# A graph layer kernel: one cast moved a chunk ahead, a fifth buffer, split stores, another bias product, and zero products

## What was changed

In the build, ACT casts the high part of chunk n+1 before the middle part of chunk n. The parts have five buffers in place of four, taken in turn over both layers. The four chunks of the last tile of each layer are stored in two pieces, the high and middle parts after the middle cast and the low part after its own. The bias of the tokens is multiplied with the slice sums over all 128 rows (the loaded bias is repeated on every row), ahead of the token products, in place of a one-column sum, a copy of it on ACT and eight one-row products behind them. In five places TensorE multiplies zeros before it waits, once more at the start.

```diff
+def sends_of(n):
+    return 2 if n // CH % NT == NT - 1 else 1
+def sent_by(n):
+    return 16 * sum(sends_of(m) for m in range(n % BUF, n + 1, BUF))
...
+            def send_in_two(n):
...
+                sp.wait_ge(mid_ready, n + 1)
+                sp.dma_start(to[:, 2 * c:2 * c + 2, 0:2, :], parts[:, n % BUF, :, 0:2, :]).then_inc(part_sent[n % BUF], 16)
+                sp.wait_ge(lo_ready, n + 1)
+                sp.dma_start(to[:, 2 * c:2 * c + 2, 2, :], parts[:, n % BUF, :, 2, :]).then_inc(part_sent[n % BUF], 16)
...
             def hi(tile, c):
                 n = tile * CH + c
+                if n >= BUF:
+                    act.wait_ge(part_sent[n % BUF], sent_by(n - BUF))
                 act.wait_ge(chunk_mm, n + 1)
...
             def transform(j):
                 for c in range(CH):
-                    if j:
-                        act.wait_ge(part_sent[c], j * 16)
                     hi(j, c)
                     if c == 0 and j + 1 < NT:
                         root(j + 1)
                     if c == 2 and j + 1 < NT:
                         save_xT(j + 1, base[:, j + 1, :])
-                    mid(j, c)
+                    if c:
+                        mid(j, c - 1)
+                    elif j:
+                        mid(j - 1, CH - 1)
...
+            def keep_busy(n, to, cols):
+                moving = zeros[:, :] if cols == D else onehot[:, 0:4, :].rearrange("p s n -> p (s n)")
+                for _ in range(n):
+                    mm(bank[to][:, 0:cols], zeros[:, 0:P], moving, start=True, stop=True, skip_group_check=True)
+
+            keep_busy(7, "agg0", D)
             transposes(0)
...
                 add_tile(0, i)
+            keep_busy(7, "t0", 512)
             for n in range(DONE_BY[NT - 1], NT * CH):
                 message(n)
...
             logits(NT - 1)
+            keep_busy(15, "agg0", 512)
             slices(NT - 1)
...
-            mm(bank["self"][:, :], ones[:, :], swsum[:, :], start=True, stop=True)
-            mm(bank["tr"][0:1, :], ones[:, 0:1], swsum[:, :], start=True, stop=True).then_inc(norm_mm, 1)
+            mm(bank["self"][:, :], ones[:, :], swsum[:, :], start=True, stop=True).then_inc(norm_mm, 1)
+            for a in range(HP):
+                pair = slice(a * P, (a + 1) * P)
+                mm(bank["c0"][:, pair], bfx_all[:, pair], swsum[:, pair], start=(a == 0), stop=True, skip_group_check=True)
...
-            pe.wait_ge(norm_saved, 1)
-            for a in range(HP):
-                pair = slice(a * P, (a + 1) * P)
-                last = mm(bank["c0"][:, pair], bfx_row[0:1, pair], sw[0:1, pair], start=False, stop=True, skip_group_check=True)
             last.then_inc(tok_mm, 1)
+            keep_busy(4, "agg1", 512)
             pe.wait_ge(tok_ready, 2)
...
             last.then_inc(qkv_mm, 1)
+            keep_busy(5, "agg1", 512)
             pe.wait_ge(qkv_saved, 4)
...
             last.then_inc(vo_mm, 1)
+            keep_busy(8, "agg1", 512)
             pe.wait_ge(att_ready, 2)
```

More of the change, by code:

```diff
@@ L34 @@
 CH = 4
+BUF = 5
 CW = R * D // CH
@@ L85, in rgcn_slice_attention @@
         o = K2 * R * D
-        parts = area[:, o:o + CH * 2 * ROW // 2].bitcast(bf16).rearrange("p (c r h d) -> p c r h d", c=CH, r=2, h=3)
-        o += CH * 2 * ROW // 2
+        parts = area[:, o:o + BUF * 2 * ROW // 2].bitcast(bf16).rearrange("p (c r h d) -> p c r h d", c=BUF, r=2, h=3)
+        o += BUF * 2 * ROW // 2
         resid = area[:, o:o + CH * CW].rearrange("p (b m) -> p b m", b=CH)
@@ L100, in rgcn_slice_attention @@
         xT = sb("xT", [P, K2, P])
-        bfx_row = sb("bfx_row", [1, HG])
+        bfx_all = sb("bfx_all", [P, HG])
         sw = sb("sw", [P, HG])
@@ L198, in rgcn_slice_attention @@
         x2_full = [sem("x2_full0"), sem("x2_full1")]
-        part_sent = [sem(f"part_sent{c}") for c in range(CH)]
+        part_sent = [sem(f"part_sent{b}") for b in range(BUF)]
         slot_full = [sem(f"slot_full{i}") for i in range(RING)]
@@ L211, in rgcn_slice_attention @@
         norm1_steps norm2_steps slice_steps swsum_steps tail_steps
-        late_hots sums_done norm_mm norm_saved ttn_ready tok_mm tok_ready qkv_mm qkv_saved score_mm score_ready score_exp att_ready attT_mm attT_saved
+        late_hots sums_done norm_mm ttn_ready tok_mm tok_ready qkv_mm qkv_saved score_mm score_ready score_exp att_ready attT_mm attT_saved
         vo_mm vo_saved mix_mm mix_saved pairs_set out_mm out_ready""".split()
@@ L222, in rgcn_slice_attention @@
          norm1_steps, norm2_steps, slice_steps, swsum_steps, tail_steps,
-         late_hots, sums_done, norm_mm, norm_saved, ttn_ready, tok_mm, tok_ready, qkv_mm, qkv_saved, score_mm, score_ready, score_exp, att_ready, attT_mm, attT_saved,
+         late_hots, sums_done, norm_mm, ttn_ready, tok_mm, tok_ready, qkv_mm, qkv_saved, score_mm, score_ready, score_exp, att_ready, attT_mm, attT_saved,
          vo_mm, vo_saved, mix_mm, mix_saved, pairs_set, out_mm, out_ready) = (sems[name] for name in names)
@@ L283, in _ @@
                     n += 1
-            sp.dma_start(bfx_row[:, :], b_fx.rearrange("(a n) -> a n", a=1)).then_inc(ld_small, 16)
+            sp.dma_start(bfx_all[:, :], b_fx.rearrange("(a n) -> a n", a=1).to_broadcast([P, HG])).then_inc(ld_small, 16)
             n += 1
             assert n == SMALL_LOADS
+            def send_in_two(n):
+                tile, c = n // CH, n % CH
+                to = (msg1 if tile < NT else msg2).rearrange("(t p r) (h d) -> t p r h d", p=P, r=R, h=3)[tile if tile < NT else 2 * NT - 1 - tile]
+                sp.wait_ge(mid_ready, n + 1)
+                sp.dma_start(to[:, 2 * c:2 * c + 2, 0:2, :], parts[:, n % BUF, :, 0:2, :]).then_inc(part_sent[n % BUF], 16)
+                sp.wait_ge(lo_ready, n + 1)
+                sp.dma_start(to[:, 2 * c:2 * c + 2, 2, :], parts[:, n % BUF, :, 2, :]).then_inc(part_sent[n % BUF], 16)
             for j in range(NT):
@@ L294, in _ @@
                 for c in range(CH):
-                    sp.wait_ge(lo_ready, j * CH + c + 1)
+                    n = j * CH + c
+                    if j == NT - 1:
+                        send_in_two(n)
+                        continue
+                    sp.wait_ge(lo_ready, n + 1)
                     sp.dma_start(msg_tiles[0][j, :, c * 2 * ROW:(c + 1) * 2 * ROW],
-                                 parts[:, c, :, :, :].rearrange("p r h d -> p (r h d)")).then_inc(part_sent[c], 16)
+                                 parts[:, n % BUF, :, :, :].rearrange("p r h d -> p (r h d)")).then_inc(part_sent[n % BUF], 16)
             sp.wait_ge(ends_ready, 1)
@@ L324, in _ @@
             for c in range(CH):
-                sp.wait_ge(lo_ready, (2 * NT - 1) * CH + c + 1)
-                sp.dma_start(msg_tiles[1][0, :, c * 2 * ROW:(c + 1) * 2 * ROW],
-                             parts[:, c, :, :, :].rearrange("p r h d -> p (r h d)")).then_inc(part_sent[c], 16)
+                send_in_two((2 * NT - 1) * CH + c)
             announce(1)
@@ L380, in _ @@
                     pool.wait_ge(mid_ready, j * CH + c + 1)
-                    nc.gpsimd.tensor_tensor(out=parts[:, c, :, 2, :], in0=resid[:, c, :].rearrange("p (r d) -> p r d", r=2),
-                                            in1=parts[:, c, :, 1, :], op=ALU.subtract).then_inc(lo_ready, 1)
+                    b = (j * CH + c) % BUF
+                    nc.gpsimd.tensor_tensor(out=parts[:, b, :, 2, :], in0=resid[:, c, :].rearrange("p (r d) -> p r d", r=2),
+                                            in1=parts[:, b, :, 1, :], op=ALU.subtract).then_inc(lo_ready, 1)
             pool.wait_ge(ends_ready, 1)
@@ L403, in _ @@
             for layer in range(2):
-                for c in range(CH):
-                    pool.wait_ge(part_sent[c], 16 * NT * (layer + 1))
+                for n in range((layer + 1) * NT * CH - BUF, (layer + 1) * NT * CH):
+                    pool.wait_ge(part_sent[n % BUF], sent_by(n))
                 if layer:
@@ L438, in hi @@
                 n = tile * CH + c
+                if n >= BUF:
+                    act.wait_ge(part_sent[n % BUF], sent_by(n - BUF))
                 act.wait_ge(chunk_mm, n + 1)
                 at = build_chunk[c] if tile < NT else item_chunk[n % 3]
-                nc.scalar.copy(parts[:, c, :, 0, :], at[:, :].rearrange("p (r d) -> p r d", r=2)).then_inc(hi_ready, 1)
+                nc.scalar.copy(parts[:, n % BUF, :, 0, :], at[:, :].rearrange("p (r d) -> p r d", r=2)).then_inc(hi_ready, 1)
             def mid(tile, c):
@@ L446, in mid @@
                 at = resid[:, c, :] if tile < NT else item_chunk[n % 3][:, :]
-                nc.scalar.copy(parts[:, c, :, 1, :], at.rearrange("p (r d) -> p r d", r=2)).then_inc(mid_ready, 1)
+                nc.scalar.copy(parts[:, n % BUF, :, 1, :], at.rearrange("p (r d) -> p r d", r=2)).then_inc(mid_ready, 1)
             def transform(j):
                 for c in range(CH):
-                    if j:
```

(16 more changed lines are left out.)

## The computation

```python
def layer(x, W, self_w, b):                  # twice, relu between
    xW = einsum('ni,rio->rno', x, W)         # 8 products per node
    msg = xW[edge_type, src]                 # one row of 256 per edge
    return segment_sum(msg, dst, 2500) + x @ self_w + b
x = x + gnn(layernorm(x))
xn = layernorm(x)
fx = xn @ W_fx + b_fx;  xm = xn @ W_x + b_x  # 8 heads x 64
w  = softmax((xm @ W_slice + b_slice) / clip(temperature, 0.1, 5), -1)
token = einsum('hnc,hng->hgc', fx, w) / (w.sum(nodes) + 1e-5)
q, k, v = token @ W_q, token @ W_k, token @ W_v
out = x + (einsum('hgk,hkc,hng', softmax(q k^T / 8), v, w)) @ W_out + b_out
```

## Baseline

| what | value |
|---|---|
| median of 3 runs | 1072.73 us (1072.72 to 1075.27) |
| the profiled execution's own time | 1071.04 us |
| its span in the trace | 1069.3 us, 12861 instructions |
| mean granted TensorE clock | 0.885 of full speed |
| TensorE busy | 822.0 us (77%) |
| DVE busy | 419.5 us (39%) |
| ACT busy | 284.8 us (27%) |
| POOL busy | 700.1 us (65%), of it 594.9 us in 626 gathers of 0.95 us |
| POOL idle before gathers | 215.6 us, of it 133.0 us issue |
| the chain that ended last | PE 39%, DMA 21%, issue 12%, POOL 10%, DVE 10%, ACT 6% |

### Profiler output for the unedited kernel

The page is one execution under the profiler, slowest core; times in us unless marked ns, Lnnn a source line. Parts: engine busy times, 40 slices in busy tenths (PEclk is TensorE's granted clock), DMA queues, the critical chain, the costliest instruction groups (busy, mean ns, idle before and its releaser), DMA issues.

```text
span 1069.3 us, 12861 instructions
## 1 busy us (share of the span) xinstructions
PE 822.0 (77%) x3095; PEld 426.9 (40%) x3128; DVE 419.5 (39%) x785; ACT 284.8 (27%) x529; POOL 700.1 (65%) x730
## 2 busy tenths in 40 slices
PE   6989996598889888887545478888878665755778
PEld 2443432244444343333212244544444332423367
DVE  5678787443334343341000245544423320400333
ACT  3556654032233232331000123333313110200110
POOL 4456665777777777777775377777777777777100
PEclk9999998699999999999666789989888787875889
DMA  7545555688788788886654465555556555555202
GB/s 231 187 179 208 219 211 208 206 253 267 247 259 264 242 273 266 260 271 199 181 158 120 159 172 169 166 165 166 168 163 167 164 161 157 160 156 158 80 25 72
DMA packets 80830, 201.50 MB, mean 188 GB/s; under 512 B 15929, under 2 KB 29741, under 8 KB 80782
## 3 DMA queue, kind: packets, MB, share of 16 engines
q0 software_dynamic: 40064, 123.12, 40.6%
q1 hardware_dynamic: 24374, 42.62, 11.1%
q10 hardware_dynamic: 16344, 35.20, 8.8%
HBM read 135.40 MB, written 65.47 MB: 188 GB/s over the span
## 4 chain that ended last, share of the span: by engine, by line
PE 39%; DMA 21%; issue 12%; POOL 10%; DVE 10%; ACT 6%; SPq 1%; DVEq 0%; POOLq 0%; ACTq 0%
DMA ring<-msg,idx 19%; POOL ring L374 10%; PE agg L1103 10%; PE c L1007 5%; PE agg L1105 5%; DVE area L638 4%; ACT area L441 4%; PE c L1215 3%; PE c L1059 3%; PE self L1007 3%; PE agg L1114 2%; PE agg L1106 2%; PE t L1066 2%; DMA msg<-area 1%; DVE area L643 1%
## 5 line engine op out<-in xcount | busy, mean ns | idle before, releaser
L374 POOL DMA_INDIRECT ring<-msg,idx x626 | 594.9, 950 | 215.6 <-issue 133.0
L1103 PE MATMUL agg<-ring,onehot 128*128 x996 | 179.7, 321 | 105.4 <-SPq L321 90.1
L1007 PE MATMUL c<-area,base 128*128 128x512 f32 x372 | 179.3, 619 | 13.5 <-ACT base L421 8.3
L1103 PEld LDWEIGHTS agg<-ring,onehot 128*128 x996 | 103.6, 104 | 180.0 <-issue 153.5
L1105 PE MATMUL agg<-ring,onehot 128*128 x300 | 121.0, 421 | 54.4 <-SPq L321 48.4
L381 POOL TENSOR_TENSOR area<-area 128x512 bf16<-128x512 f32 x80 | 100.5, 1257 | 77.4 <-ACT area L447 77.4
L1106 PE MATMUL agg<-ring,onehot 128*128 x332 | 97.7, 294 | 26.1 <-SPq L321 21.7
L1007 PEld LDWEIGHTS c<-area,base 128*128 128x128 f32 x372 | 68.7, 196 | 106.2 <-issue 72.4
L441 ACT CAST area<-c 128x512 bf16<-128x512 f32 x93 | 54.3, 584 | 150.8 <-PE c L1007 140.6
L1105 PEld LDWEIGHTS agg<-ring,onehot 128*128 x332 | 33.6, 101 | 145.9 <-issue 130.1
L434 ACT ACTIVATE std<-mv,eps 128x1 f32<-128x1 f32 x40 | 11.8, 295 | 263.8 <-DVE mv L618 263.8
(11 more groups left out here) (177 smaller groups left out, 839.8 us busy)
## 6 DMA issues: line engine op xcount, KB each, us to landing
msg<-area SPq DMA_DIRECT2D x84, 384.0 KB, 2.4
msg<-area ACTq DMA_DIRECT2D x76, 384.0 KB, 4.0
ring<-msg,idx POOLq DMA_INDIRECT x626, 3.1
xin<-in_x SPq DMA_DIRECT2D x19, 128.0 KB, 2.6
xin<-in_x ACTq DMA_DIRECT2D x19, 128.0 KB, 3.1
out<-onehot SPq DMA_DIRECT2D x19, 128.0 KB, 1.7
area<-in_L_gnn_W ACTq DMA_DIRECT2D x8, 256.0 KB, 4.3
area<-in_L_gnn_W SPq DMA_DIRECT2D x2, 1024.0 KB, 6.8
```

Source lines behind the costliest of these rows:

```text
L374: nc.gpsimd.indirect_dma_start(ring[:, c % RING, :], None, (msg1, msg2)[layer], bass.IndirectOffsetOnAxis(ap=idx[:, at:at + 1].bitcast(u32 ...
L1007: last = mm(to[:, :], node_rows(tile, k), wrel[:, k, c * CW:(c + 1) * CW], start=(k == 0), stop=(k == K2 - 1))
L1103: last = mm(aggs[i % 2], hot, rows(part * D, (part + 1) * D), start=False, stop=True, skip_group_check=True)
```

## Measured

The edit hardly moved the run time (-0.49%).

The changed kernel takes 1068.13 us (median of 5 runs, 1066.33 to 1069.03) against 1072.80 us before: ratio 0.9951, 95% interval 0.9932 to 0.9970. That is 4.7 us less, a third of the 14.6 us forecast, and outside the stated range of 1052 to 1066 us.

What follows compares the result with a forecast made beforehand. POOL's gathers were taken to fix both gather stages, and the loop of ACT's casts and DVE's rest the build, with TensorE next. Savings of 10 (build) + 1 (changes of layer) + 3.6 (tail) = 14.6 us gave 1058 us, range 1052 to 1066.

Steps and rivals of the forecast that it cites:

- the build's gain: Build: with the high cast one chunk ahead, about 75 chunks at 0.13 us less each give 10 us.
- the limit that was forecast: Build: once the loop of casts is open, TensorE limits at 1.81 us a chunk, taken as 1.80.
- The case named for the slow side: Build keeps DVE's old pace; half-clock zero products cost 2 us each at change of layer and tail: 1076 us; slower: 0.02.
- The tail: Tail: bias products of 1.15 us leave the chain, zero products holding the clock counted 2.5 us; 3.6 us together.
- The change of layer and the last stores: Change of layer: eight products 3.4 for 5.40 us, transposes delayed 0.5 to 2; with smaller last store 1 us less.

## Looking back

### Why the prediction was wrong by 10 us

**The main cause: the build's gain did not come, because DVE's comparisons and its normalization had to wait for POOL's subtractions.** The prediction opened the loop of ACT's high cast, DVE's rest and ACT's middle cast (1.94 us a chunk) and looked for the next limit among the engines one by one: TensorE 1.81, DVE 1.54, POOL 1.26 us a chunk. The step that failed is this one, that DVE and POOL each have their own time. DVE's one-hot comparisons and its normalization do not run while POOL's subtraction runs, and what stands behind them on DVE waits too. Before the change the order of the loop kept this small: in a tile of 7.74 us the comparisons of 512 columns took 0.68, 0.68 and 0.83 us, the normalization 0.41 us, and POOL waited about 0.24 us twice. With the cast ahead the order was lost: in the tile of 8.08 us two comparisons took 1.31 and 1.64 us and the normalization 1.06 us, 2.2 us of blocking on DVE. The mean comparison grew from 725 to 1163 ns, the mean normalization from 414 to 1082 ns, and DVE's busy time in 60 us from 47.6 to 58.0 us, which is 1.95 us a chunk in place of 1.54: DVE had become as slow as the loop that was opened.

The 8.08 us hold in the middle of the build. The eight tiles from 103 to 168 us took 2.1 us more than before; the build was 0.8 us behind when they began and made up 1.5 us behind them.

With POOL's subtraction cut to half of the columns, and nothing else, the changed kernel fell from 1068.1 to 1050.9 us, the comparison returned to 734 ns, a tile took 7.09 us, and TensorE was busy for all of 60 us. The same cut in the kernel before left its tile at 7.73 us. So the limit that was forecast, TensorE at about 1.8 us a chunk, exists and lies at 1.77; it was behind another one. With the casts back in their old order and the rest of the change kept, the kernel took 1066.0 us (ratio to before 0.9936, against 0.9951 with the cast ahead; the intervals overlap).

By the Trainium skill's page "SBUF — State Buffer", section "Who interferes with whom", VectorE and GpSimd share a pair of SBUF ports under an exclusive lock; a VectorE instruction with two SBUF inputs contends with a GpSimd instruction that reads SBUF, and one with at most one SBUF input outside its two-port modes does not. The trace agrees: the comparison has two SBUF inputs and was stretched, and the rest, which reads one operand from PSUM, stayed at 0.68 us. The same page counts VectorE's two-port modes as holders of the lock, which would cover the normalization with its single f32 input. That it was blocked is measured, 1082 ns for 414; that such a mode is the reason is not shown, as its undisturbed 0.41 us is no shorter than the 0.42 us in which DVE copies as many columns from PSUM at the change of layer.

**The case named for the slow side, DVE setting the old pace of the build through its waits for ACT and zero products delaying other work, came half true.** In the changed build DVE did set the pace, busy for 97% of 80 to 140 us, but by being blocked, not by its own waits. The old pace was not DVE's: with the cast ahead and POOL's subtraction halved, DVE kept up with 7.09 us a tile, below the old 7.74. The kernel was not slower, because the zero products gained more than they delayed.

**The tail: forecast 3.6 us less, measured 4.06 us less in the two traces.** From the sums to the token products (queries, keys and values) 1.33 us less (the forecast said 1.15 for the bias), from there to the scores 1.37 us less, and from the mix products to the output products 1.53 us less. The granted clock was 0.66 in 1015 to 1020 us and in 1025 to 1030 us before, and 1.00 in both after. The step held, and not only in one execution: the tail lasted 66.7 to 66.9 us in three profiled kernels with the zero products, and 71.0 to 71.9 us in three without them.

**The change of layer and the last stores: forecast 1 us less, measured 1.2 us at the change of layer.** This came from the first two chunks' products, 3.70 in place of 5.40 us, and depends on the execution: the stage took 17.67 us after the change and 17.79 us with the short subtraction, but 18.81 us in the kernel with the old order of casts, where the zero products themselves ran at half speed; before the change it took 18.87 us. Splitting the stores gave little: from the start of the last low part to the first gather of layer two 5.46 us after, 5.28 before; in the build 5.35 after, 5.89 before. Without any zero products the changed kernel took 1073.5 us, 5.3 us more, and was no faster than the kernel before (ratio 1.0003, interval 0.9990 to 1.0016): they alone carry the measured gain.

**What stays open: the start of the build.** The input rows of the third tile were used 1.7 to 2.4 us later in all four kernels with the wide bias load (at 21.7 to 22.2 us) than in the two without it (at 19.8 and 19.9 us), and DVE waited for them, 2.26 us in the changed kernel. The load of the bias onto all 128 rows is issued just ahead of those rows on the same queue, at 17.28 and 17.91 us. That it delays them was not tried.

### What to carry to other kernels

Where DVE and POOL work at the same time, do not call DVE free by its own time alone: its instructions that exclude POOL, and all behind them, may have to wait, here 2.2 us a tile. A first warning is the sum of the lengths of both: 4 x 1.16 us of subtractions, 0.53 + 3 x 0.68 us of comparisons and 0.41 us of normalization are 7.6 us of a tile of 7.74. This sum is an estimate on the high side, as recorded lengths overlap where one side takes over from the other, and it is no floor that explains the 8.08 us: one of the two was running for 7.0 us of a tile before and for 6.8 us after. It says that the order of the two matters. An engine whose busy time rises while its number of instructions falls is being blocked, and the mean length of each group says by whom. Products of zeros in TensorE's waits are worth their place where half-speed products stand on the path behind them, but they delay the next work if they themselves start at half speed.

### What the runs showed of the hardware

A DVE instruction that is blocked by POOL is recorded as busy: a comparison of 0.68 us alone had a mean of 1.16 us in the changed build, while POOL's subtraction had means of 1.27 us before and 1.23 us after. The side that comes second waits: before the change a subtraction that began 0.29 us after a comparison took 1.41 us in place of 1.15, and in the changed build a comparison that began 0.39 us after a subtraction took 1.31 us in place of 0.68.

Products with a stationary matrix of zeros hold the granted clock; the moving operand was the buffer of one-hot columns, and zeros only in those at the start of the kernel. With such products in its waits the tail had a granted clock of 0.99 to 1.00 in three profiled kernels, and its slice products took 1.98 or 1.99 us, its token products 1.56 us and its mix products 2.01 us in each. In each of three without them some of these ran at half speed, and not the same ones: token products 2.94 and mix products 3.55 us before the change, slice products 3.78 us in the kernel before with the short subtraction, slice products 3.78 and mix products 3.69 us in the changed kernel without zero products. At the change of layer one profiled run found the clock at 1.00 in 583 to 586 us and another, with the same zero products, at 0.50; the length of that stage was 17.7 and 18.8 us. By the Trainium skill's page "TensorE: Matmul & The Clock Gate", section "What's actually happening", the throttled state is the default and activity releases it. The tail's rows agree, and in them products with a zero stationary matrix count as activity.
